# Returned expert rows: one accumulating transfer and one add per group instead of two loads and two adds

## The edit

Groups 0 to 2: the first returned rows of a group are no longer loaded and added by GpSimd. One DMA per group, issued by GpSimd with an addition as its operation (`join`), adds them into the tile that holds the group's own part. The second rows are loaded by a plain transfer from SyncE and added by GpSimd as before. All three groups' own parts now go through DRAM, group 2's too, and each transfer of a group gives a partition four neighbouring tokens (`side_by_side`), not one token out of each tile; the final stores go two tokens to a partition. GpSimd makes `att_low` of group 3 behind the three accumulating DMAs and ahead of its six adds. In the last projection each of the four tiles has a bank of its own and reports by itself.

```diff
-        sums_of.append(rows[(LAST - 1) % 2][:, :, :])
-        fetched = [[over(f"fetched{g}{j}", ...) for j in range(2)] for g in range(LAST)]
+                   for n in ("gate6", "gate7", "gate0")]
+        fetched = [over(f"fetched{g}", *PAIRS_AT[g], D, TILES)[:, :].rearrange("p (t d) -> p t d", t=TILES)
+                   for g in range(LAST)]
...
+        def proj_at(g, t):
+            if g < LAST:
+                return MT[t // 2][:, (t % 2) * D:(t % 2 + 1) * D]
+            return (DN + MT)[t][:, 0:D]
...
+        def side_by_side(rows_in, first):
+            return rows_in[first:first + GT, :].rearrange("(p t) d -> p t d", t=TILES)
... SyncE
+            def load_part(g):
+                sp.dma_start(sums_of[g], side_by_side(part, g * GT)).then_inc(part_loaded[g], 16)
+
             sp.wait_ge(gu_ps, at(LAST, 4 * E, 24))
-            for g in range(2):
-                sp.dma_start(sums_of[g], part[g * GT:(g + 1) * GT, :].rearrange("(t p) d -> p t d", p=P))\
-                    .then_inc(part_loaded, 16)
+            for g in range(LAST - 1):
+                load_part(g)
+            store_part(LAST - 1)
+            sp.wait_ge(gu_ps, at(LAST, 4 * E, 28))
+            load_part(LAST - 1)
...
             for g in range(LAST):
-                for j in range(2):
-                    first = SPARE + j * REGION + g * GT
-                    source = returned[first:first + GT, :]
-                    sp.dma_start(fetched[g][j], source.rearrange("(t p) d -> p t d", p=P)).then_inc(fetched_rows[g], 16)
-            for n in range(LAST * TILES):
-                sp.wait_ge(summed, n // 2 + 1)
-                sp.dma_start(out[n * P:(n + 1) * P, :], sums_of[n // TILES][:, n % TILES, :]).then_inc(stored, 16)
+                sp.dma_start(fetched[g], side_by_side(returned, SPARE + REGION + g * GT)).then_inc(fetched_rows[g], 16)
+            for n in range(2 * LAST):
+                g, pair = n // 2, slice(2 * (n % 2), 2 * (n % 2) + 2)
+                sp.wait_ge(summed, n + 1)
+                sp.dma_start(side_by_side(out, g * GT)[:, pair, :], sums_of[g][:, pair, :]).then_inc(stored, 16)
... GpSimd
-            def add_first(n):
-                ...
-            def add_second(n):
-                ...
+            def join(g):
+                pool.wait_ge(part_loaded[g], 16)
+                nc.gpsimd.dma_start(sums_of[g], side_by_side(returned, SPARE + g * GT), accum_op=ALU.add)\
+                    .then_inc(joined[g], 16)
+
+            def add_fetched(n):
+                g, pair = n // 2, slice(2 * (n % 2), 2 * (n % 2) + 2)
+                pool.wait_ge(joined[g], 16)
+                pool.wait_ge(fetched_rows[g], 16)
+                nc.gpsimd.tensor_tensor(sums_of[g][:, pair, :], sums_of[g][:, pair, :], fetched[g][:, pair, :],
                                         ALU.add).then_inc(summed, 1)
...
+            for n in range(RINGS):
+                pool.wait_ge(made_stored[n], stored_by(UNITS, n))
+            for g in range(LAST):
+                join(g)
+            att_low(LAST)
             for n in range(2 * LAST):
-                add_first(n)
-                if n == 1:
-                    att_low(LAST)
-                if n:
-                    add_second(n - 1)
-            add_second(2 * LAST - 1)
+                add_fetched(n)
... TensorE, project_o
-                    o = late_banks(g)[t // 2][:, (t % 2) * D:(t % 2 + 1) * D]
+                    o = proj_at(g, t)
+                    if g == LAST and t >= 2:
+                        pe.wait_ge(y_added, JOBS - 7 + t)
...
-                    if t % 2:
-                        ins.then_inc(proj_ps, 1)
+                    ins.then_inc(proj_ps, 1)
... VectorE, result
-                    if t % 2 == 0:
-                        dve.wait_ge(proj_ps, at(g, 2, t // 2 + 1))
-                    v.tensor_tensor(rows[g % 2][:, t, :], rows[g % 2][:, t, :],
-                                    late_banks(g)[t // 2][:, (t % 2) * D:(t % 2 + 1) * D], ALU.add)\
+                    if g == LAST or t % 2 == 0:
+                        dve.wait_ge(proj_ps, at(g, TILES, t + 1 if g == LAST else t + 2))
+                    v.tensor_tensor(rows[g % 2][:, t, :], rows[g % 2][:, t, :], proj_at(g, t), ALU.add)\
                         .then_inc(result_ready, 1)
```

More of the change, by code:

```diff
@@ L189, in build @@
         sums_of = [over(f"sums_{n}", w_lo_at, n, D, TILES)[:, :].rearrange("p (t d) -> p t d", t=TILES)
-                   for n in ("gate6", "gate7")]
-        sums_of.append(rows[(LAST - 1) % 2][:, :, :])
-        fetched = [[over(f"fetched{g}{j}", *PAIRS_AT[2 * g + j], D, TILES)[:, :].rearrange("p (t d) -> p t d", t=TILES)
-                    for j in range(2)] for g in range(LAST)]
+                   for n in ("gate6", "gate7", "gate0")]
+        fetched = [over(f"fetched{g}", *PAIRS_AT[g], D, TILES)[:, :].rearrange("p (t d) -> p t d", t=TILES)
+                   for g in range(LAST)]
         att = ln[:, :, :].rearrange("p (c b) t -> p c b t", c=KC)
@@ L342, in build @@
         part_stored = sem("part_stored")
-        part_loaded = sem("part_loaded")
+        part_loaded = [sem(f"part_loaded{g}") for g in range(LAST)]
         ids_made = sem("ids_made")
@@ L352, in build @@
         made_stored = [sem(f"made_stored{n}") for n in range(RINGS)]
-        fetched_rows = [sem(f"fetched_rows{n}") for n in range(LAST)]
+        joined = [sem(f"joined{g}") for g in range(LAST)]
+        fetched_rows = [sem(f"fetched_rows{g}") for g in range(LAST)]
+        summed = sem("summed")
         tokens_made = sem("tokens_made")
@@ L356, in build @@
         norm_x_loaded = [sem(f"norm_x_loaded{h}") for h in range(2)]
-        first_added = sem("first_added")
-        summed = sem("summed")
         def at(g, per, n):
@@ L452, in _, with store_part @@
                 sp.dma_start(empty, weighted[0][:, 0:1, :].broadcast_to([P, empty.shape[1], D + 1])).then_inc(cleared, 16)
+            def store_part(g):
+                for t in range(TILES):
+                    sp.wait_ge(result_ready, at(g, TILES, t + 1))
+                    sp.dma_start(part[g * GT + t * P:g * GT + (t + 1) * P, :], rows[g % 2][:, t, :])\
+                        .then_inc(part_stored, 16)
+                sp.wait_ge(part_stored, at(g, 16 * TILES, 16 * TILES))
             for g in range(2):
@@ L458, in _ @@
                         .then_inc(norm_x_loaded[half], 16)
[L459 to L463, removed]
+                store_part(g)
                 for half in range(2):
@@ L492, in _ @@
             for g in range(LAST):
-                for j in range(2):
-                    first = SPARE + j * REGION + g * GT
-                    source = returned[first:first + GT, :]
-                    sp.dma_start(fetched[g][j], source.rearrange("(t p) d -> p t d", p=P)).then_inc(fetched_rows[g], 16)
-            for n in range(LAST * TILES):
-                sp.wait_ge(summed, n // 2 + 1)
-                sp.dma_start(out[n * P:(n + 1) * P, :], sums_of[n // TILES][:, n % TILES, :]).then_inc(stored, 16)
-            sp.wait_ge(stored, 16 * TILES * GROUPS)
+                sp.dma_start(fetched[g], side_by_side(returned, SPARE + REGION + g * GT)).then_inc(fetched_rows[g], 16)
[3 more added lines that the diff above has]
+                sp.dma_start(side_by_side(out, g * GT)[:, pair, :], sums_of[g][:, pair, :]).then_inc(stored, 16)
+            sp.wait_ge(stored, 16 * (2 * LAST + TILES))
         @block.gpsimd
@@ L620, in return_rows @@
                                                  made[u % RINGS][:, i, :], None).then_inc(made_stored[u % RINGS], 16)
-            def add_first(n):
-                g, pair = n // 2, slice(2 * (n % 2), 2 * (n % 2) + 2)
-                pool.wait_ge(fetched_rows[g], 16 * 2)
-                nc.gpsimd.tensor_tensor(fetched[g][0][:, pair, :], fetched[g][0][:, pair, :], fetched[g][1][:, pair, :],
-                                        ALU.add).then_inc(first_added, 1)
-            def add_second(n):
[L629 to L635, removed]
+            def join(g):
[3 more added lines that the diff above has]
+            def add_fetched(n):
+                g, pair = n // 2, slice(2 * (n % 2), 2 * (n % 2) + 2)
+                pool.wait_ge(joined[g], 16)
+                pool.wait_ge(fetched_rows[g], 16)
+                nc.gpsimd.tensor_tensor(sums_of[g][:, pair, :], sums_of[g][:, pair, :], fetched[g][:, pair, :],
                                         ALU.add).then_inc(summed, 1)
@@ L1924 @@
     returned = nc.dram_tensor("returned", (SPARE + 2 * REGION, D), F32).ap()
-    part = nc.dram_tensor("part", (2 * GT, D), F32).ap()
+    part = nc.dram_tensor("part", (REGION, D), F32).ap()
     build(nc, *args, sorted_rows, returned, part, out)
```

## The program it belongs to

```python
xn = _layernorm(x, axis=-1)
attn = einsum('btd,ed->bte', normed, Wo)                 # output projection of the second attention
# second mixture: each token takes the two experts with the largest logits
top_w, top_i = jax.lax.top_k(logits, 2);  top_w = softmax(top_w)
y = einsum('td,edo->eto', xf, expert_w) + expert_b[:, None, :]
x = x + attn + einsum('te,eto->to', gates, y)            # gates: top_w at top_i, else 0
```

## The kernel as it stood

| | |
|---|---|
| time, median of 3 runs | 437.26 us (437.18 to 437.58) |
| time of the profiled execution | 437.48 us |
| its span in the trace | 435.7 us |
| TensorE matmul busy | 424.1 us (97%) |
| VectorE busy | 347.3 us (80%) |
| ScalarE busy | 177.9 us (41%) |
| GpSimd busy | 170.7 us (39%) |
| DMA moved | 45.84 MB, mean 105 GB/s |
| granted TensorE clock, mean | 0.995 of full speed |

### One profiled run, no edit

The page is one execution under the profiler, slowest core; times in us unless marked ns, Lnnn a source line. Parts: engine busy times, 40 slices in busy tenths (PEclk is TensorE's granted clock), DMA queues, the critical chain, the costliest instruction groups (busy, mean ns, idle before and its releaser), DMA issues.

```text
span 435.7 us, 7495 instructions
## 1 busy us (share of the span) xinstructions
PE 424.1 (97%) x2520; PEld 369.7 (85%) x2520; DVE 347.3 (80%) x1090; ACT 177.9 (41%) x333; POOL 170.7 (39%) x201
## 2 busy tenths in 40 slices
PE   7999999999999999999999999999999999999993
PEld 5788888987888998878888989789889888999883
DVE  6787899998899668889994898899977566667882
ACT  5445445423262826342446234423552253525030
POOL 2416479351026202500064707010720064727387
PEclk9999999999999999999999999999999999999997
DMA  8992499990002130000021300000203613512375
GB/s 287 300 415 76 137 251 269 267 247 20 2 12 86 50 97 2 0 2 1 2 97 35 112 2 0 2 0 2 79 20 95 196 49 122 183 50 93 131 244 174
DMA packets 33382, 45.84 MB, mean 105 GB/s; under 512 B 2696, under 2 KB 29600, under 8 KB 32704
## 3 DMA queue, kind: packets, MB, share of 16 engines
q1 hardware_dynamic: 29712, 37.32, 29.5%
q0 software_dynamic: 2640, 7.22, 4.7%
q10 hardware_dynamic: 992, 0.81, 0.6%
HBM read 22.22 MB, written 23.13 MB: 104 GB/s over the span
## 4 chain that ended last, share of the span: by engine, by line
PE 85%; POOL 5%; issue 3%; DMA 2%; DVE 2%; ACT 1%; POOLq 0%; SPq 0%; DVEq 0%
PE D L687 25%; PE G L687 23%; PE U L687 23%; PE M L687 8%; POOL returned L619 2%; POOL fetched L625 2%; PE M L696 1%; PE D L716 1%; DMA fetched<-returned 1%; PE M L813 1%; DMA rows<-x 1%; PE M L838 1%; PE M L708 1%; DMA returned<-made_down,w_raw 1%; DVE w_lo L1343 1%
## 5 line engine op out<-in xcount | busy, mean ns | idle before, releaser
L687 PE MATMUL D<-w_hi,mid_hi 128*128 128x256 f32 x264 | 75.4, 286 | 0.0
L687 PE MATMUL D<-w_hi,mid_lo 128*128 128x256 f32 x264 | 74.7, 283 | 0.0
L687 PE MATMUL D<-w_lo,mid_hi 128*128 128x256 f32 x264 | 74.7, 283 | 0.0
L1091 ACT ACTIVATE mid<-G 128x512 f32<-128x512 f32 x64 | 37.9, 596 | 76.4 <-PE G L687 66.1
L1464 DVE TENSOR_TENSOR mid<-mid,U 128x512 f32<-128x512 f32 x64 | 43.3, 685 | 26.0 <-PE U L687 13.2
L530 POOL TENSOR_TENSOR w_lo<-w_raw,w_hi 128x512 fp32r<-128x512 f32 x35 | 46.9, 1371 | 27.2 <-ACT w_hi L1064 18.7
L1478 DVE SCALAR_TENSOR_TENSOR rows<-D,weight,rows 128x256 f32<-128x256 f32 x128 | 54.0, 476 | 4.4 <-PE D L687 4.1
L1064 ACT ACTIVATE mid_hi<-mid 128x512 fp32r<-128x512 f32 x64 | 39.9, 630 | 37.4 <-DVE mid L1464 37.2
L1343 DVE TENSOR_TENSOR mid_lo<-mid,mid_hi 128x512 fp32r<-128x512 f32 x64 | 48.3, 774 | 6.1 <-ACT mid_hi L1064 4.6
L687 PEld LDWEIGHTS D<-w_hi,mid_hi 128*128 128x128 f32 x264 | 50.5, 191 | 1.7 <-issue 1.0
L687 PEld LDWEIGHTS D<-w_lo,mid_hi 128*128 128x128 f32 x264 | 50.6, 192 | 0.7
(11 more groups left out here) (355 smaller groups left out, 955.2 us busy)
## 6 DMA issues: line engine op xcount, KB each, us to landing
sorted_rows<-weighted SPq DMA_DIRECT2D x8, 1542.0 KB, 21.2
w_raw<-weights SPq DMA_DIRECT2D x5, 1024.0 KB, 18.2
stage<-sorted_rows SPq DMA_DIRECT2D x31, 128.5 KB, 2.2
fetched<-returned SPq DMA_DIRECT2D x6, 512.0 KB, 6.5
w_raw<-weights SPq DMA_DIRECT2D x3, 768.0 KB, 11.4
rows<-x SPq DMA_DIRECT2D x7, 256.0 KB, 3.2
w_raw<-weights SPq DMA_DIRECT2D x4, 256.0 KB, 5.6
w_raw<-weights SPq DMA_DIRECT2D x2, 512.0 KB, 7.3
```

What stands on the lines that cost most here:

```text
L687: ins = nc.tensor.matmul(out_ap, a, b, start=(first and n == 0), stop=(last and n == 3 * len(pairs) - 1))
L1091: nc.scalar.activation(mid[:, c, :], GU[2 * c][:, :], ACT.Silu).then_inc(silu_ready, 1)
```

## Timing with the edit

Run time went down by 1.0%.

The changed kernel takes 432.95 us (median of 4 runs, 432.74 to 433.01) against 437.22 us for the kernel before in the same comparison: a ratio of 0.990, with a 95% interval of 0.9886 to 0.9915, or 4.3 us less. The span of the profiled execution went from 435.7 to 431.0 us. About 0.3 us of that difference is not the change: in the profiled execution of before the first work was a little late, and its rows stay 0.2 to 0.3 us behind those of the others up to the last returned rows (407.66 against 407.37 for the same instruction).

The account below looks back on a forecast made before the run. GpSimd was taken to bound the old end, group 3 the new: last addition 428.9, store 1.8 and closing 0.4 give a span of 431.2, 4.5 us less, so 432.8, put at 433.0 us (432.3 to 436.5 in 8 of 10).

Parts of the forecast that it names:

- Six adds leave GpSimd, 7.5 us: GpSimd's chain at the end: six adds of about 1.25 us each are taken away, 7.5 us in all.
- Issues of about 1 us each, the attention's low half done near 417: GpSimd: three added DMA issues, out by 414; att_low (2.54 us) ends near 417, ahead of its need at 424.94.
- A byte that is added in transfer costs twice, so the last join lands at about 424.5 and the adds end at 427: Accumulating transfers: 3 MB take near 13.5 us if a byte costs double; the last two adds follow, their store by 430.
- Then group 3 sets the end, with a store of 1.8 us behind it: End of span: group 3's last addition at about 428.9, a 1.8 us store and 0.4 us closing give 431.2.
- The overlap of the last addition, about 0.35 us: Group 3's projection: two last additions (0.75 us together) become one behind the last tile, ending about 428.9 instead of 429.24.
- Group 2's part through DRAM costs nothing: Transfers: moving group 2's part through DRAM falls in time with free queues, at no cost.
- The strongest way to the other side, joins at a quarter of the plain rate: Accumulating transfers: last lands near 433, span ends 438.5, time 440; chance of slower 0.15.
- the mark of 430.6: Landing of the last join: any later than 430.6 and the time passes the old one.
- friction: Whole kernel: a little allowance on top of the summed time, taking 432.8 to 433.0 us.

## Afterwards

### Why the prediction was right

The prediction (433.0 us, 432.3 to 436.5, faster with 0.78) held: 432.95 us. The main cause of the 4.3 us: GpSimd's chain behind the last returned rows no longer ends the kernel. It was fourteen operations of about 1.25 us (twelve adds, two subtractions for the last attention) from 415.69 to 433.1; now it is six, from 419.31 to 426.88, and group 3's projection, its addition and store end the span, at 431.0 in place of 435.7. A join below is the accumulating transfer that adds a group's first returned rows to its own part.

- *Six adds leave GpSimd, 7.5 us.* Right. With the old projection put back into the changed kernel, the time was 433.20 us, so the joins and the layout bring 4.07 of the 4.3 us. The new layout of loads and stores, with group 2's part through DRAM and all twelve adds kept, took 436.41 us: 0.86 us of the gain. The step between the two, 3.2 us, is what handing six adds to the transfers is worth here; no run has the joins without the layout. The chain ended sooner by more, 6.2 us (433.1 to 426.88, with 0.3 us of it the late start of that one profiled execution); the rest is cut off by group 3's end. The two subtractions also left the chain, since the wait for the first join (landed at 419.24) covers them, and that wait starts the chain 3.6 us later. Moved ahead alone they would have won nothing by an estimate: they end at 418.21 here, and twelve adds of 1.25 us behind that end at 433.2.
- *Issues of about 1 us each, the attention's low half done near 417.* Close: the three accumulating issues took 2.77 us together, and the low half ended 1.2 us later than forecast, at 418.21, held by ScalarE's high half rather than by the issues, but still well before the projection starts at 424.55.
- *A byte that is added in transfer costs twice, so the last join lands at about 424.5 and the adds end at 427.* Right: 424.3 and 426.88. The rates show the factor: at equally full transfer engines the joins moved 205 GB/s, and the same transfers as plain copies, which leave the groups' own parts out of the output, 422 GB/s (with the last of the plain loads beside them). The Trainium skill ("Collectives: The Full Stack", section "The bandwidth ceiling: the fold count and why AG ≠ RS ≠ AR") says of collectives that a reduce-scatter runs at half the rate of an all-gather because its add reads two sources. The trace agrees in the factor, 0.49 here; no run shows the reason.
- *Then group 3 sets the end, with a store of 1.8 us behind it.* Right in the sum, incomplete as a cause. The store took 2.0 us, and the two limits lie closer than the prediction had it. With half of group 3's projection left out (1.4 us of TensorE) the time was 432.96 us, unchanged: the last store was issued sooner and landed after 3.1 us in place of 2.0. With the joins as plain copies it was 432.50 us, the stores landing after 1.7 us by the median in place of 2.4. With both it was 431.68 us. So the end is shared: group 3's projection sets when its last rows can be stored, and the joins' backlog (GpSimd's sums, stored late because the joins fill the transfer engines until 424.3) sets how soon such a store can land. GpSimd's own last store is not the end: the last packets on the queue that carries it are over at 429.2 in the changed kernel, those of group 3's stores at 430.3. The Trainium skill ("DMA: Bandwidth & Descriptors", section "Issuing engines are not separate DMA queues") says that transfers issued from different engines interleave on the same sixteen DMA engines. The trace agrees: ScalarE's stores landed after 1.7 us in place of 2.4 when only GpSimd's transfers were made cheaper.
- *The overlap of the last addition, about 0.35 us.* Each tile of the last projection has its own bank, so one addition of 0.42 us is left behind the last tile, not two of 0.75 us. In the trace it is 0.34 us (428.87 against 428.53), in the medians 0.25 us. In the kernel before the same edit alone gave 437.19 us against 437.26, nothing, because GpSimd ended 4.3 us behind group 3.
- *Group 2's part through DRAM costs nothing.* Right in that no cost shows, but the layout that goes with it was not counted as a gain: with four neighbouring tokens to a partition the loads ran at 404 GB/s in place of 349, and GpSimd's chain started and ended 0.44 us sooner than in an execution without the layout that began as early. With some 0.2 us behind the last add and a rest that the traces do not show, this is the 0.86 us above. It did not change the sum, since the forecast end was group 3's and not GpSimd's.
- *The strongest way to the other side, joins at a quarter of the plain rate.* It did not come. The last join landed 6.3 us before the mark of 430.6 from which on the old time would have been reached. The margin for the adds was thin, though: it landed (424.3) just as GpSimd came to the add that needs it (424.35).

That the number came out within 0.05 us is in part luck. The forecast took the end of the last addition, 428.9, from a profiled execution that ran 0.3 us late (measured: 428.53), and its store was 0.2 us too short (1.8 for 2.0); its terms add up to 431.1 and not to 431.2, and 0.2 us were put on top for friction. These errors nearly cancel.

### What to carry to other kernels

Work of a late engine chain can be handed to transfers when the chain, and not the transfers, ends last; then ask at once which end comes next, since here some 5.9 us off the chain brought 4.3 us. Where two ends lie within half a microsecond, shortening one alone shows nothing (a shorter last projection: 432.96 us against 432.95) or a part (cheaper transfers: 432.50 us): cut both together (431.68 us) before calling either one harmless. An edit that is worth nothing alone (a bank of its own for each tile of the last projection: 437.19 us against 437.26) may be worth a little behind another, so judge it in the kernel where its line ends last.

### What the runs showed of the hardware that was not expected

- The time of a small store at the end is not a constant: the last 128 KB landed 2.0 us after issue in the changed kernel, 3.1 us when issued sooner into the same backlog (in an execution some 0.3 us slower than its median), and 1.9 us with plain copies ahead of it and the same early issue.
- An accumulating issue costs GpSimd more than a plain one of the same shape: 2.77 us for three against 1.68 us.
- The addition halves the rate of a transfer but does not double the time to landing here: as plain copies the joins took 7.9 us by the median, beside three loads of the same size that landed after 4.8 us, and with the addition 10.7 us.
- Loads with 4 KB in one piece to a partition ran at 404 GB/s, with four pieces of 1 KB at 349 GB/s, both with the transfer engines full.
